# Second attention layer: another key order inside a 128-key tile, and four moves of 128 rows in place of sixteen of 32 rows

## The diff under test

The transposed keys are written to their bank at a stride of 32 columns, so that the key 4y+c of a tile stands in column 32c+y. After the block transposition, the row of 32-partition group g and partition y holds, for each c, the key 4y+c, so one transfer from 32 partitions (all four c) fills 128 partitions of `moved` in the order of v's rows. Sixteen transfers of 64 KB become four of 256 KB; each still writes rows of 2 KB. The semaphore counts follow (16 for each transfer).

```diff
@@ -263,6 +263,7 @@
 
 
 MOVES = TB * TB * 16
+MOVES1 = TB * 16
 TURN_AT, MOVE_AT, LAND_AT, PV_AT, REST_AT = 1, 4, 8, 10, 12
 
 
@@ -679,6 +680,9 @@
         def w_words(x):
             return w_part(x, raw_qk, raw_v, raw_out)
 
+        def keys(rows):
+            return rows.rearrange("p (c y) -> p y c", c=TB)
+
         def by_block(rows):
             return rows.rearrange("p (g x) -> p g x", g=TB)
 
@@ -752,9 +756,7 @@
                     sp.wait_ge(s_free, m.done(USES1, ("pv", (slot - 2) % SLOTS), -1 if slot < 2 else 0))
                     sp.nop(nofuse=True)
                 for g in range(TB):
-                    for c in range(TB):
-                        sp.dma_start(moved[32 * c:32 * c + 32, k, g],
-                                     blocks[32 * g:32 * g + 32, k, c]).then_inc(s_move[k], 16)
+                    sp.dma_start(moved[:, k, g], blocks[32 * g:32 * g + 32, k]).then_inc(s_move[k], 16)
                 wait_past(sp, s_inv_rows, m, 16 * SLOTS, 16 * (slot + 1))
                 sp.nop(nofuse=True)
                 wait_past(sp, s_inv_all, m, 16 * SLOTS, 16 * slot)
@@ -820,7 +822,8 @@
                         pe.wait_ge(s_yn, m.done(USES1, ("y", r, b, TB - 1), d, of_y))
                     at = (h + 2 * (kind == "tk")) * HD
                     for t in range(TB):
-                        last = pe.transpose(bank[:, t * P:(t + 1) * P], y[:, b, t, at:at + HD], ident[:])
+                        to = bank[:, t * P:(t + 1) * P]
+                        last = pe.transpose(to if kind == "tq" else keys(to), y[:, b, t, at:at + HD], ident[:])
                 else:
                     slot = x[1] + d * SLOTS
                     r, b, h = pair_of(x[1])
@@ -962,7 +965,7 @@
 
             def landed_hi(m, slot, k):
                 if k == 0:
-                    wait_past(act, s_move[slot % 2], m, SLOTS // 2 * MOVES, (slot // 2 + 1) * MOVES)
+                    wait_past(act, s_move[slot % 2], m, SLOTS // 2 * MOVES1, (slot // 2 + 1) * MOVES1)
                 act.activation(probsT_hi[:, :, k], moved[:, slot % 2, :, k], ACT.Copy).then_inc(s_land_hi, 1)
 
             def output_hi(m, slot):
@@ -1146,7 +1149,7 @@
                 wait_past(dve, s_exp, m, TILES, n + 1)
                 if t == 0 and not (m.first and slot < 2):
                     dve.nop(nofuse=True)
-                    wait_past(dve, s_move[slot % 2], m, SLOTS // 2 * MOVES, slot // 2 * MOVES)
+                    wait_past(dve, s_move[slot % 2], m, SLOTS // 2 * MOVES1, slot // 2 * MOVES1)
                 to = blocks[:, slot % 2].rearrange("p c k x -> p k c x")[:, :, :, 32 * t:32 * t + 32]
                 dve.transpose(to, probs[:, n % NPR]).then_inc(s_block, 1)
 
```

## The computation

```python
q = rmsnorm((x @ Wq + bq).reshape(b, n, 32, 128), gq)
k = rmsnorm((x @ Wk + bk).reshape(b, n, 32, 128), gk)
v = (x @ Wv + bv).reshape(b, n, 32, 128)
scores = jnp.einsum('bnhd,bmhd->bhnm', q, k) * scale
attn = jax.nn.softmax(scores, axis=-1)
out = jnp.einsum('bhnm,bmhd->bnhd', attn, v).reshape(b, n, 4096) @ Wo + bo
```

## Where the time went without the edit

| what | value |
|---|---|
| time, median of 3 runs (lowest to highest) | 2169.48 us (2168.19 to 2174.43) |
| profiled execution: its time, its span | 2171.16 us, 2169.2 us |
| granted PE clock, mean of the span | 0.987 |
| PE busy | 2081.9 us, 96% |
| DVE, ACT, POOL busy | 75%, 62%, 57% |
| moves of the second layer, L756 | 1024, 64 KB each, first at 850.8 us, last at 1936.6 us |

### One profiled run, no edit

The page is one execution under the profiler, slowest core; times in us unless marked ns, Lnnn a source line. Parts: engine busy times, 40 slices in busy tenths (PEclk is TensorE's granted clock), DMA queues, the critical chain, the costliest instruction groups (busy, mean ns, idle before and its releaser), DMA issues.

```text
span 2169.2 us, 37874 instructions
## 1 busy us (share of the span) xinstructions
PE 2081.9 (96%) x10535; PEld 1751.8 (81%) x10535; DVE 1629.3 (75%) x2969; ACT 1349.3 (62%) x3638; POOL 1230.4 (57%) x990
## 2 busy tenths in 40 slices
PE   6999999999999879999999999999999999979998
PEld 5788888888888657888888888888888888857787
DVE  6778888787888766877777778777777878876422
ACT  5877777777777546666565656666565656645321
POOL 3878787697786554554454645454454645356300
PEclk9999999999999989999999999999999999999999
DMA  2634444444444523555544455444544444562210
GB/s 84 136 101 121 115 104 124 104 119 114 118 105 123 133 68 79 113 116 113 114 116 102 104 118 115 103 107 109 127 111 99 107 113 103 130 150 87 88 54 25
DMA packets 219134, 231.69 MB, mean 107 GB/s; under 512 B 100528, under 2 KB 130384, under 8 KB 218992
## 3 DMA queue, kind: packets, MB, share of 16 engines
q1 hardware_dynamic: 218992, 229.97, 44.3%
HBM read 114.23 MB, written 6.55 MB: 56 GB/s over the span
## 4 chain that ended last, share of the span: by engine, by line
PE 71%; POOL 12%; issue 6%; DVE 4%; SPq 3%; ACT 2%; DMA 1%; POOLq 0%; DVEq 0%; ACTq 0%
PE l_general L83 13%; PE l_general L84 13%; PE l_general L85 13%; PE l_score L83 4%; PE l_out L83 4%; PE l_score L85 4%; PE l_score L84 4%; PE l_out L84 4%; PE l_out L85 4%; POOL l_rope L2257 3%; PE l_general L823 2%; POOL l_probsT_lo L90 2%; POOL l_qT_lo L90 2%; SPq L756 2%; PE ffn_h L83 2%
## 5 line engine op out<-in xcount | busy, mean ns | idle before, releaser
L90 POOL TENSOR_TENSOR l_probsT_lo<-l_moved,l_probsT_hi 128x512 fp32r<-128x512 f32 (+2 forms) x261 | 286.6, 1104 | 287.3 <-ACT l_probsT_hi L966 261.5
L960 ACT ACTIVATE l_probs<-l_score,l_negtop 128x512 f32<-128x512 f32 x256 | 176.1, 688 | 362.2 <-DVE l_negtop L1136 352.3
L90 DVE TENSOR_TENSOR l_probsT_lo<-l_moved,l_probsT_hi 128x512 fp32r<-128x512 f32 x251 | 281.0, 1120 | 30.8 <-ACT l_probsT_hi L966 30.4
L1136 DVE TENSOR_REDUCE l_negtop<-l_score 128x1 f32<-128x512 f32 x256 | 175.6, 686 | 91.3 <-PE l_score L85 88.9
L2059 ACT ACTIVATE l_probs<-l_score,l_negtop 128x128 f32<-128x128 f32 (+3 forms) x256 | 134.9, 527 | 168.3 <-DVE l_negtop L2172 167.5
L83 PE MATMUL l_out<-l_w_out_lo,l_oT_hi 128*128 128x512 f32 x512 | 208.2, 407 | 2.9 <-DVE l_oT_lo L90 2.9
L83 PE MATMUL l_score<-l_kT_lo,l_qT_hi 128*128 128x512 f32 (+3 forms) x512 | 190.3, 372 | 19.6 <-POOL l_qT_lo L90 8.3
L2172 DVE CUSTOM_DVE_ANT_0 l_score<-l_score,l_mask 128x128 f32<-128x128 f32 (+3 forms) x256 | 125.9, 492 | 109.5 <-PE l_score L85 108.2
L85 PE MATMUL l_out<-l_w_out_hi,l_oT_hi 128*128 128x512 f32 x512 | 201.1, 393 | 0.0
L84 PE MATMUL l_out<-l_w_out_hi,l_oT_lo 128*128 128x512 f32 x512 | 201.0, 393 | 0.0
L83 PE MATMUL l_general<-l_w_qk_lo,xT_hi 128*128 128x512 f32 x504 | 197.4, 392 | 0.0
(11 more groups left out here) (251 smaller groups left out, 6237.5 us busy)
## 6 DMA issues: line engine op xcount, KB each, us to landing
l_moved<-l_blocks SPq DMA_DIRECT2D x1024, 64.0 KB
l_moved<-l_blocks SPq DMA_DIRECT2D x512, 80.0 KB
l_inv_all<-inv_rows SPq DMA_DIRECT2D x32, 512.0 KB, 4.1
l_raw_out<-l_wo SPq DMA_DIRECT2D x64, 256.0 KB, 4.1
l_inv_all<-inv_rows SPq DMA_DIRECT2D x64, 256.0 KB, 3.6
l_raw_q<-l_wq SPq DMA_DIRECT2D x32, 256.0 KB, 4.1
l_raw_qk<-l_wq SPq DMA_DIRECT2D x64, 128.0 KB, 2.9
l_raw_qk<-l_wk SPq DMA_DIRECT2D x64, 128.0 KB, 3.0
```

The costliest lines, as they stand in the source:

```text
L90: return engine.tensor_tensor(out, full, hi.bitcast(F32), ALU.subtract)
L960: act.activation(probs[:, n % NPR], score[n % 2][:], ACT.Exp, bias=negtop[:, n:n + 1], accum_out=total[:, n:n + 1]).then_inc(s_exp, 1)
L1136: dve.tensor_reduce(negtop[:, n:n + 1], score[n % 2][:], AXX, ALU.max, negate=True)\
```

## Measured

The kernel needs nearly the same time, 0.22% less.

| what | before | after |
|---|---|---|
| time, median (runs, lowest to highest) | 2174.14 us (20, 2168.19 to 2178.80) | 2169.49 us (20, 2164.27 to 2172.42) |
| ratio after to before, 95% interval | | 0.9978 (0.9970 to 0.9986) |
| profiled execution: its time, its span | 2171.16 us, 2169.2 us | 2172.29 us, 2170.5 us |
| issues on SPq for a slot's moves | 16 of 64 KB | 4 of 256 KB |
| packets; under 512 B | 219134; 100528 | 206844; 88240 |

The kernel is 4.65 us faster by the medians, 3.0 to 6.5 us by the interval. The two profiled executions say the opposite (2169.2 us against 2170.5 us), so a span alone can't be read here; the stretches can. The first fence has the stretches of the kernel after, to be read against the earlier trace rows.

The account below looks back on a forecast made before the run. TensorE was taken as the bound, full in the steady passes, with gain only from its waits in the closing: 2.0 + 1.7 = 3.7 us, 3.5 us taken, 2169.5 - 3.5 = 2166 us, range 2159 to 2172 us.

Parts of the forecast that it names:

- The steady passes: Steady stretch: TensorE is busy 200.00 of 200 us, so the sixteen issues sit behind it and earlier landings only lengthen slack.
- The closing: End of the attention: TensorE waits 13.3 us in 6 waits; 3.7 us of this should go, 3.5 us taken.
- a landing that VectorE waits for: Closing, chain before the 7.52 us wait: without VectorE's 2.04 us stand, work comes some 2 us earlier; other 5 us stay.
- four small waits: Closing: TensorE's remaining four waits, 1.7 us in sum, belong to a slot whose moves landed late and should go.
- The 4.08 us for the last slot: Closing, last slot's product: the wait stays, since its rounding needs the product before to leave the single high buffer.
- the queue count only in the closing: Whole kernel: time taken from the queue counts only where TensorE waits for moved probabilities, which is in the closing.
- Twelve of sixteen issues, about 7.8 us a slot: Queue of the moves: issues the change takes away in each slot, sized by the 10.38 us of sixteen.
- The risk of slower, strided writes of TensorE: Key transpositions, 64 slots: doubled write cost adds up to 38 us, about 2204 us; slower by over 0.3% given 0.13.

## Looking back

### Why the prediction was right, and which of its steps missed

The main cause of what the traces show is in the closing, the last slots of the last pass: with four moves to a slot in place of sixteen, VectorE (2.04 us) and ScalarE (0.82 us) no longer wait for moves to land, and TensorE's longest wait there fell from 7.52 to 6.07 us. Between the traces with and without it this is worth about 2.1 us on TensorE. The measured 4.65 us is more than that, and the rest of it is in part open.

**The steady passes give nothing.** The prediction said that TensorE is full there and the sixteen issues lie behind it. It held: TensorE is busy 200.00 of 200 us with and without the change, and in the two traces of the changed kernel its instructions keep their distance to those of the kernel before within 0.4 us from 895 to 1880 us.

**The closing was forecast at 3.7 us (2.0 us for a landing that VectorE waits for, 1.7 us for four small waits), of which 3.5 us were taken.** The mechanism was right. The slot ahead of the sixth of eight held the queue for 9.3 us where it had held it for 13.5 us, so the moves of the sixth start at 1897.15 us, where they started at 1900.60 us, and they take four issues. VectorE's wait of 2.04 us for their landing is gone, and the maximum, the exponential and the roundings behind it come earlier. With the four moves in the last four slots alone, and sixteen in the other 60, that wait was gone as well, and TensorE's wait behind it was 6.07 us as with the whole change; with the opposite, sixteen in those four and four in the other 60, they were 1.90 and 7.37 us. ScalarE waited 0.36 to 1.02 us for the landing of the slot before in all five traces with sixteen moves in the closing, and not at all in the three with four. From 1880 us to the product behind the long wait TensorE gains 2.4 us in both traces of the changed kernel and 1.9 us with four moves in the closing alone; the four other traces with sixteen moves there lie within 0.4 us of the first.

Both terms were sized too large. The 2.0 us were worth 1.45 us on TensorE (7.52 to 6.07 us). The four small waits fell from 1.7 to 1.0 us, not to nothing, since GpSimd takes 5.47 us for the four roundings of that slot in either kernel, and two of the waits are for this pace. They also differ by themselves: in a second trace of the unchanged kernel they summed to 1.2 us. The 4.08 us for the last slot stayed (4.12 us), as the prediction had it.

**The clock behind the long wait takes time, but the change adds none of it as far as the traces show.** TensorE idles 6.07 us before that product and works at the lower clock behind it (0.73 granted from 1921 to 1930 us in one trace of the changed kernel, 0.82 in the other; 0.77 and 0.72 in the two of the kernel before). In the changed kernel 1.4 and 1.7 us of the 2.4 us were left at 1955 us, counted against the first trace of the kernel before. But the other traces with sixteen moves in the closing came out between 0.3 us ahead of that trace and 1.5 us behind it over the same stretch. By the means, the three traces with four moves there are 2.1 us ahead of the five with sixteen at 1955 us, and 2.2 us ahead at the product.

**The first pass was left out.** The prediction let the queue count only in the closing. With sixteen moves ScalarE waited 0.28 to 1.47 us for the landing of the second slot's moves in each of four traces; TensorE lost nothing by it in two of them, 0.3 us in one and 1.6 us in one. With four moves there ScalarE waited in none of three. When 3.58 us of other issues were put ahead of those moves in the kernel before, TensorE idled 3.70 us, went to the lower clock, and the kernel took 0.24% more (interval 0.11 to 0.36%).

**"Twelve of sixteen issues, about 7.8 us a slot, are taken from the queue" was wrong.** Four issues take 4.17 us in a steady slot where sixteen took 10.01 us, 5.8 us less, and the queue then stands for the landing of the reciprocals' write (177.6 us in 43 waits from 1000 to 1800 us, none before), so that the time a slot holds the queue fell by 2.7 us only, from 12.0 to 9.3 us in the mean. This cost nothing, because what the closing and the opening needed was the moves' own place in the queue. The Trainium skill, "DMA: Bandwidth & Descriptors", section "Rules for kernel authors", says that a last dimension which isn't contiguous becomes one descriptor per element. The write of 2 KB is of that kind by its code, and in one steady slot of the changed kernel what waits for its landing went out 10.8 us after it (1401.68 to 1412.48 us), but no run here wrote it contiguously.

**The risk of slower, strided writes of TensorE did not come.** The prediction put it at up to 38 us. With the new key order and still sixteen moves the ratio to the kernel before was 1.0002 (0.9993 to 1.0011), and the transpositions took 272 ns as before. The Trainium skill, "PSUM — Partial Sum Buffer", section "Specifications (TRN2)", says that any access pattern that isn't contiguous slows matmuls significantly; for a float32 transposition of 128 x 128 written at a stride of 32 columns the trace disagrees, and the measurement decides.

**The size.** The forecast of 2166 us was 3.5 us less than 2169.5 us, the median of three runs of the kernel before; twenty runs of it had a median of 2174.14 us. The measured 2169.49 us is inside the range of 2159 to 2172 us, but that the level and the gain both came out higher, and offset each other in part, is luck. The gain is the better test: forecast 3.5 us, first comparison 4.65 us (interval 3.0 to 6.5 us). The same two kernels, compared again, gave a ratio of 0.9994 (0.9984 to 1.0003), 1.3 us, at most 3.5 us. The two intervals share only 3.0 to 3.5 us. What the traces account for is about 2.1 us in the closing, and 0 to 1.6 us in the first pass. The rest of the 4.65 us is not accounted for: the kernel before had medians of 2169.3 to 2174.2 us in five groups of runs, and its slower executions, up to 2178.8 us in the first comparison, were not among those traced. That more of them had the wait in the first pass with the lower clock behind it is possible, and not shown.

### What to carry to other kernels

Fewer issues on a queue are worth what the engine that bounds the kernel waits for that queue. In this kernel that was at the ends of the pipeline, in its filling and its draining, and not in the steady stretch where the issues are many. Look there for waits that end in a landing, and ask of each how little slack it has in executions other than the one traced: one of 0.28 us in a trace was 1.47 us in the next. Trace the unchanged kernel twice before a loss or a gain of 1 us is put down to a change. When a change frees an in-order queue, read which wait stands next in it before the freed time is counted.

### What the runs showed of the hardware

- An issue of 64 KB took 0.59 us of the queue and one of 256 KB 0.65 us (medians), but four of the larger in a row took 4.2 us in steady slots, 1.04 us each in the mean.
- The same bytes in four transfers from 32 partitions to 128 kept the DMA engines busy 0.65 to 0.67 of the time, and in sixteen 0.46 to 0.52, whether the sixteen wrote 32 adjacent rows or every fourth row. Other loads landed later meanwhile: the 128 KB loads of the query and key weights in 4.2 to 4.7 us (three traces) in place of 2.8 to 3.0 us (five). Why was not tried.
- A wait of 3.7 us on a TensorE that had been full moved its instructions by 6.4 us. The granted clock behind it was 0.62, and twelve matmuls started 0.43 us apart in place of 0.23 us.
- Stretches at the lower clock differ from execution to execution by 1 to 2 us: at the entry of the last part (1970 to 2000 us) six of the seven other traces, the unchanged kernel's second among them, lost 1.4 to 1.6 us against the first trace of the kernel before.
